# Two transformer layers on one core: first group's banks, buffers and step order changed, zero products added

## The chip, the core and the metric

The kernel runs on one core of a Trainium2 chip. The metric is the time of one execution on the device, in microseconds. The core has five engines with an instruction queue each, worked through in order: TensorE (PE, with its weight loads listed as PEld), VectorE (DVE), ScalarE (ACT), GpSimd (POOL) and SyncE (SP), which only issues DMAs here.

## What is computed

Sixteen sequences of 128 rows and 128 columns go through two layers:

```
x = x + L0_xattn(layernorm(x), ctx)      # 16 heads of 8, mask, softmax times group_prob, wo
x = x + L0_ffn(layernorm(x))             # gate/up/down 128x512, activations rounded to 8 bit, weights ternary
x = x + L1_xattn(layernorm(x), ctx)      # own layernorm, 16 heads of 64, w_out, tanh(gate)
x = x + L1_ffn(layernorm(x))             # router, top 2 of 8 experts, silu(gate)*up, down, 256 wide
```

## The kernel before

The sixteen sequences are four groups of four tiles (GB = 4). Layer 0 of group g is called "first", g here written A0 to A3; layer 1 is "second", written B0 to B3.

**First layer of a group.** `x_stats`, `x_norm`, `x_turn`, `kv`, `q` make normalised input, keys, values and queries. `k_bias`, `q_bias` (ACT) copy keys and queries out of PSUM, `k_split`, `q_split` (DVE) cut them into three bf16 parts, and `k_go`, `k_come`, `q_go`, `q_come` (SP) send the parts to DRAM and bring them back stacked, in k_st and q_st. Then follow 16 units of attention (UNITS0: tile j, four heads each): `S` (mask product and four score products, PE), `max` (DVE), `exp` (ACT), `inverse` (DVE), `weigh` (POOL, even units) or `product` (DVE, odd units), `T` (four transposes, PE), `T_in` (ACT), `O` (values, PE). The FFN works on single tiles: `gather`, `wo`, `wo_out`, `q_stats`, `q_root`, `quantise`, `q_turn`, `q_copy`, `up`, `tanh`, `gated`, `requant`, `h_turn`, `h_copy`, `down`, `out`. PARTS = (4, 1, 1, 1): group 0 goes from `wo` to `q_copy` one tile at a time, the others all four tiles at once.

**Second layer of a group.** `n1`, `n2`, `n3`, `t_turn`, `t_high`, `t_low` normalise and turn; `V` makes values (8 products). Eight chunks (C1, two heads each) follow: `K`, `Q`, `key`, `query`, `S`, `max0/1`, `exp0/1`, `inverse0/1`, `share0/1` (POOL), `T0/1`, `T_in0/1`, `O`, `attended`, `W`. Then come `x3` with its norm, router (`logits`, `shift`, `lexp`, `choose`, `c_turn`, `c_rows`, `c_go`), and sixteen expert chunks (NCH): `gate`, `up`, `tanh`, `gated`, `hidden`, `mix` (POOL), `down`, and at last `sum`, `put`.

**Weights.** Eight rounds (`high` on ACT, `low` on DVE, `keep` on SP) split the second layer's weights in two parts and write them to DRAM, from where `attn_chunk` and `expert_chunk` fetch 256 KB each. `ternary` (DVE) rounds the FFN's weights.

**What sets the order.** `schedule()` gives each step of each group a stamp, start + pace * (k * period + at), from the tables QUERY, ATTEND, FFN, CONTEXT, CHUNK, ROUTE, EXPERT and the lists FIRST_STARTS and SECOND_STARTS. Steps are sorted by stamp, and each engine issues its own steps in that order. The stamps set an order alone; an engine still waits at each step for its inputs. `Banks` gives each product a PSUM bank out of a pool (`a_pool`, `b_pool`), always the one used longest ago, and the product waits until the bank's last reader is done.

In the order before, the work stands in these stages: A0 attention; the inputs of A1 and `wo` to `quantise` of A0; A1 attention with the FFN of A0 and V of B0; chunks of B0 with the FFN of A1; experts of B0 with A2 attention; chunks of B1 with the FFN of A2; experts of B1 with A3 attention; chunks of B2 with the FFN of A3; experts of B2 with chunks of B3; experts of B3.

Of the kernel before, what the change touches and what calls it, by code (L numbers as in the profile page):

```python
# [94 lines left out]
QUERY = (
    ((1, 0, ((15203.95, "kv"), (15224.46, "x_root"), (15249.99, "x_stats"), (15276.55, "k_bias"),
      (15319.08, "x_norm"), (15329.49, "k_go"), (15342, "x_turn"), (15345.12, "q_go"), (15355.88, "k_come"),
      (15369.31, "q_come"), (15371.86, "k_split"), (15374.38, "x_copy"), (15381.71, "q"), (17091.71, "hide"),
      (17098.21, "v_out"), (69593.01, "q_split"), (69650.64, "q_bias"),)),),
    ((1, 0, ((-901.49, "kv"), (-160.42, "k_bias"), (-69.85, "x_stats"), (-59.54, "hide"), (-58.19, "x_norm"),  # L100
      (151.63, "x_root"), (242.37, "k_go"), (293.16, "v_out"), (294.42, "x_turn"), (304.26, "q"), (309.87, "k_split"),
      (341.69, "q_split"), (381.56, "k_come"), (381.95, "q_go"), (805.25, "x_copy"), (1202.92, "q_come"),
      (2549.75, "q_bias"),)),),
    ((1, 0, ((-540.27, "kv"), (-508.1, "x_stats"), (-419.73, "x_root"), (-72.71, "v_out"), (-63.96, "k_bias"),
      (10.56, "k_go"), (11.93, "q_go"), (13.26, "x_norm"), (14.55, "k_come"), (19.81, "k_split"), (25.09, "x_turn"),
      (28.16, "x_copy"), (35.7, "q"), (36.17, "q_bias"), (39.3, "hide"), (42.3, "q_split"), (44.67, "q_come"),)),),
    ((1, 0, ((-411.1, "q_go"), (-222.65, "k_go"), (-196.78, "k_come"), (-194.35, "q_come"), (-121.7, "x_root"),
# [1360 lines left out]
```

## Time and profile before

| | us |
|---|---|
| median of 3 runs | 727.99 |
| lowest, highest | 722.35, 728.34 |
| the profiled execution, its own time | 726.63 |
| its span, first to last instruction | 724.8 |
| busy: PE, DVE, ACT, POOL | 574.5, 478.3, 389.0, 248.7 |
| mean granted TensorE clock | 0.863 |

The span is what the profile's rows cover, 1.8 us less than the execution's own time. Busy shares are of the whole span; a stage has its own.

### The profile page before, as it was taken

How to read it: one execution, taken by the hardware profiler on the slowest of the kernel's cores; microseconds unless marked ns; L12 is line 12 of the kernel's file. 1: busy time of each engine (PE TensorE's matmuls, PEld its weight loads, DVE VectorE, ACT ScalarE, POOL GpSimd, SP SyncE). 2: the span in 40 equal slices, each digit the busy share in tenths (PEclk: the TensorE clock that was granted, in tenths of full speed). 3: DMA queues.
4: the chain of work that ended last, by engine and by line, in shares of the span. 5: the costliest groups of instructions: out<-in, count | busy, mean ns of one | idle time of the engine just before them, and what ended most of it. 6: DMA issues, size and time to landing. Idle time of an engine off the chain costs nothing.

```text
span 724.8 us, 12907 instructions
## 1 busy us (share of the span) xinstructions
PE 574.5 (79%) x4184; PEld 420.1 (58%) x4184; DVE 478.3 (66%) x1267; ACT 389.0 (54%) x1405; POOL 248.7 (34%) x225
## 2 busy tenths in 40 slices
PE   3079716798789479998778599997898699997787
PEld 1035402455556357776566466775676578886676
DVE  4266897877578558768676678876684864444554
ACT  1178504665667426665767346664687266563211
POOL 0044312252222117652422136563232134453064
PEclk8565755778999869999999869999999599999699
DMA  6986576000112914213132612232111033331162
GB/s 184 228 260 220 189 206 157 0 3 15 45 59 60 246 45 117 75 57 103 45 103 88 117 60 73 80 95 83 37 45 30 1 109 108 92 117 45 37 187 69
DMA packets 67953, 70.46 MB, mean 97 GB/s; under 512 B 3632, under 2 KB 50992, under 8 KB 67888
## 3 DMA queue, kind: packets, MB, share of 16 engines
q1 hardware_dynamic: 67600, 68.86, 33.8%
q10 hardware_dynamic: 288, 0.79, 0.4%
q8 instruction: 34, 0.56, 0.3%
q14 instruction: 31, 0.25, 0.1%
HBM read 53.84 MB, written 15.79 MB: 96 GB/s over the span
## 4 chain that ended last, share of the span: by engine, by line
PE 47%; DVE 22%; issue 13%; ACT 9%; POOL 6%; DMA 2%; DVEq 1%; SPq 0%; POOLq 0%; ACTq 0%
PE bank L670 7%; PE bank L661 6%; PE bank L879 5%; ACT b_p L910 5%; PE bank L663 5%; PE bank L662 5%; PE bank L754 5%; PE bank L783 3%; POOL b_p L1047 2%; PE bank L773 2%; DVE b_nm L1232 2%; PE bank L704 2%; PE bank L722 2%; PE bank L699 2%; ACT a_p L910 2%
## 5 line engine op out<-in xcount | busy, mean ns | idle before, releaser
L910 ACT ACTIVATE a_p<-bank,a_nm 128x128 f32<-128x128 f32 x256 | 90.6, 369 | 66.2 <-DVE a_nm L1228 62.6
L1047 POOL TENSOR_TENSOR b_p<-b_p,b_sum 128x512 f32<-128x512 f32 x64 | 66.5, 1043 | 153.5 <-DVE b_sum L1206 152.5
L1068 POOL TENSOR_TENSOR work<-work 128x512 f32<-128x512 f32 x64 | 81.5, 1282 | 98.2 <-DMA work<-combine_rows 66.9
L910 ACT ACTIVATE b_p<-bank,b_nm 128x128 f32<-128x128 f32 x256 | 90.5, 380 | 40.6 <-DVE b_nm L1232 40.6
L661 PE MATMUL bank<-b_t_hi,w_slot 128*128 128x512 f32 x160 | 76.2, 476 | 13.2 <-ACT b_p L910 10.3
L1053 POOL TENSOR_TENSOR a_p<-a_p,a_sum 128x512 f32<-128x512 f32 x32 | 33.6, 1051 | 123.9 <-DVE a_sum L1206 123.9
L1228 DVE TENSOR_REDUCE a_nm<-bank 128x4 f32<-128x512 f32 x64 | 43.6, 682 | 47.6 <-PE bank L704 47.6
L879 PE MATMUL bank<-downs,work 128*128 128x128 f32 x512 | 69.1, 279 | 3.1 <-POOL work L1068 3.1
L1405 DVE SCALAR_TENSOR_TENSOR work<-work,bank 128x512 f32<-128x512 f32 x64 | 43.6, 681 | 39.2 <-ACT work L1036 24.2
L879 PEld LDWEIGHTS bank<-downs,work 128*128 128x128 f32 x512 | 63.5, 191 | 8.5 <-POOL work L1068 4.0
L1036 ACT ACTIVATE work<-bank 128x512 f32<-128x512 f32 x64 | 38.4, 600 | 53.2 <-PE bank L663 41.0
L663 PE MATMUL bank<-b_t_hi,w_slot 128*128 128x512 f32 x160 | 66.4, 415 | 0.0
L662 PE MATMUL bank<-b_t_lo,w_slot 128*128 128x512 f32 x160 | 66.3, 415 | 0.0
L1232 DVE TENSOR_REDUCE b_nm<-bank 128x4 f32<-128x512 f32 x64 | 41.4, 685 | 37.0 <-PE bank L754 37.0
L670 PE MATMUL bank<-ident,a_g 128*128 128x128 f32 x256 | 49.5, 326 | 9.1 <-POOL a_g L1061 6.5
L910 ACT ACTIVATION_READ_ACCUMULATOR b_p<-bank,b_nm 128x1 f32 x256 | 56.1, 219 | 0.0
L699 PE MATMUL bank<-neg,ident_b 128*128 128x512 bf16 x64 | 30.3, 474 | 29.9 <-issue 20.6
L1410 DVE SCALAR_TENSOR_TENSOR work<-work,bank 128x512 f32<-128x512 f32 x64 | 43.8, 684 | 14.9 <-PE bank L663 13.7
L910 ACT ACTIVATION_READ_ACCUMULATOR a_p<-bank,a_nm 128x1 f32 x256 | 52.8, 206 | 0.0
L670 PE MATMUL bank<-ident,b_p 128*128 128x128 f32 x256 | 39.7, 282 | 15.3 <-POOL b_p L1047 13.8
L1222 DVE SCALAR_TENSOR_TENSOR a_g<-a_p,a_sum,gp 128x128 f32<-128x128 f32 x128 | 49.4, 446 | 0.2
L933 ACT COPY b_pT<-bank 128x512 f32<-128x512 f32 x64 | 37.5, 589 | 21.2 <-PE bank L670 20.6
...
## 6 DMA issues: line engine op xcount, KB each, us to landing
...
```

The source lines that it names most:

```text
L661: mm(dst, lh, rh, start=start, stop=False)
L662: mm(dst, lh, rl, start=False, stop=False)
L663: return mm(dst, ll, rh, start=False, stop=stop)
L670: last = nc.tensor.transpose(dst[:, of(j)], src[:, j, :], ident[:, :])
L699: mm(dst[:, :].rearrange("p (h n) -> p h n", h=HG), ident_b[:, :], neg[:, j:j + 1, :].to_broadcast([P, HG, P]), start=True, stop=False, sk ...
L879: last = mm(sums_b(g)[:, of(j)], hf[k % 4][:, of(j)], downs[:, C1 + k, :], start=k == 0 and j == 0, stop=k == NCH - 1, skip_group_check=True)
L910: last = nc.scalar.activation(p[:, n, :], src[:, of(n)], ACT.Exp, bias=nm[:, n:n + 1], accum_out=total[:, n:n + 1])
L1047: b_shared.on(nc.gpsimd.tensor_tensor(p[:, :, :], p[:, :, :], spread(b_sum[:, h % 4, :], P), ALU.mult))
L1068: b_mixed.on(nc.gpsimd.tensor_tensor(hf[n % 4], hf[n % 4], c_b[e % 2], ALU.mult))
L1222: last = stt(a_g[u % 2][:, n, :], a_p[u % 2][:, n, :], a_sum[:, u % 4, n:n + 1], gp[:, u // NHG, :], ALU.mult, ALU.mult)
L1232: b_max.on(v.tensor_reduce(b_nm[:, h % 4, :], tiles(bank_b(g, "S", h)[:, :]), AX_X, ALU.max, negate=True))
L1410: b_hidden.on(stt(h, h, 0.5, bank_b(g, "u", k)[:, :], ALU.mult, ALU.mult))
```

## The change

Bank pools of group 0 are cut apart: A0's k, q, v, xT, S and T share banks 0, 1, 3 (before 0, 1, 3, 4, 5), its gate and up products have 4 and 5, `wo`, `q_turn` and `hidden` bank 6, its values two sets in 2 and 7; B0's V takes 2 and 7 and its turned input 3. In the other groups the first layer's `hidden` moves from bank 2 to 0 and 1. Keys and queries are copied out of PSUM into k_f and a_n instead of the exponentials' buffers a_p, so that the keys of group g+1 no longer wait for the last weights of group g, and the step `kv` becomes `k` and `v`. `k_go` and `q_go` no longer wait for the last scores of the group before; `k_come` and `q_come` do. Two products of zeros (128x512) stand ahead of each of A0's scores and one ahead of each of A1's. All tables of stamps are new, which gives a new order on all engines. The steps of a tile, their operands and their counts are the same otherwise.

```diff
+IDLE_PRODUCTS = (2, 1, 0, 0)
...
-FIRST_STARTS = (((-224.059, 0.0025), (3.686, 0.2799), (462.321, 0.629)),
+FIRST_STARTS = (((-50.2756, 0.10487), (14.0682, 0.814881), (26.5905, 0.782255)),
...
-        qk_f = [flat(b) for b in a_p]
+        qk_f = [flat(a_n), sb("k_f", [P, T])]
...
+        qk_r = flat(qx)
...
-            return [("values",)] if s == "O" and k == 0 else []
+            return [("values", k // NHG)] if s == "O" and (k % NHG == 0 if PARTS[g] > 1 else k == 0) else []
...
             if kind == "values":
-                return [2]
+                return [2] if g else [2, 7]
             if kind == "hidden":
-                return [2] if g else [6]
-            if kind in ("wo", "qxT", "g", "u"):
-                return [0, 1] if g else [3, 4]
-            return [0, 1] if g else [0, 1, 3, 4, 5]
+                return [0, 1] if g else [6]
+            if kind in ("wo", "qxT"):
+                return [0, 1] if g else [6]
+            if kind in ("g", "u"):
+                return [0, 1] if g else [4, 5]
+            return [0, 1] if g else [0, 1, 3]
...
+            if kind in ("xT", "V") and g == 0:
+                return [3] if kind == "xT" else [2, 7]
...
                 if g:
-                    sp.wait_ge(a_scored.sem, a_scored.at(g - 1, UNITS0))
+                    sp.wait_ge(stack_in.sem, stack_in.at(g - 1, 4 * 16))
...
             def stacked_come(g, n, out):
                 sp.wait_ge(out.sem, out.at(g, 16 * 3))
+                if g:
+                    sp.wait_ge(a_scored.sem, a_scored.at(g - 1, UNITS0))
...
+                    for _ in range(IDLE_PRODUCTS[g]):
+                        mm(dst[:, :].rearrange("p (h n) -> p h n", h=HG), zeros[:, :],
+                           zeros[:, :].unsqueeze(1).to_broadcast([P, HG, P]), start=True, stop=True, skip_group_check=True)
...
                 elif s == "k_bias":
                     act.wait_ge(a_k.sem, a_k.at(g))
                     if g:
-                        for last in (UNITS0 - 2, UNITS0 - 1):
-                            made, count = weighted(g - 1, last)
-                            act.wait_ge(made.sem, count)
+                        act.wait_ge(a_k_split.sem, a_k_split.at(g - 1))
...
                 elif s == "x_norm":
                     wait(g, a_rstd)
+                    if g:
+                        wait(g - 1, a_q_split)
```

**The new order, shown at three places.** TensorE, attention of group 0. Before, one unit of A0 between two others (699 and 704 are `S`, 670 is `T`, 722 is `O`):

```order
L699 MATMUL bank<-neg,ident_b 128x512
L704 MATMUL bank<-k_st,q_st 128x128 x4
L670 MATMUL bank<-ident,a_g 128x128 x4
L722 MATMUL bank<-a_gT,va 32x128 x4
```

After (707 are the zero products, 709 and 714 `S`, 677 `T`, 733 `O`, 829 `q_turn` and 836 `up` of A0's tile 0, 816 the queries of A1):

```order
L677 MATMUL bank<-ident,a_g 128x128 x4
L707 MATMUL bank<-zeros 128x512 x2
L709 MATMUL bank<-neg,ident_b 128x512
L714 MATMUL bank<-k_st,q_st 128x128 x4
L829 MATMUL bank<-ident_b,qx_b 128x128
L836 MATMUL bank<-fw_g,qxT 128x512
L836 MATMUL bank<-fw_u,qxT 128x512
L816 MATMUL bank<-a_t,w_first 128x512
L733 MATMUL bank<-a_gT,va 32x128 x4
L677 MATMUL bank<-ident,a_g 128x128 x4
```

The FFN of A0's first tile and the queries of A1, which stood behind all of A0's attention, now stand between the scores of unit 10 and the values of unit 7.

VectorE, where the first `max` of group 1 (TENSOR_REDUCE a_nm) stands. Before, right behind `quantise` of A0's last tile (1297 to 1299 end it), and with `gated` and `requant` of A0's tile 0 behind (1304, 1308, 1313):

```order
L1297 TENSOR_SCALAR s_half<-mx,f_c 128x1
L1298 TENSOR_SCALAR s_up<-mx,f_c 128x1
L1299 TENSOR_TENSOR s_both<-s_half,s_up 128x1
L1228 TENSOR_REDUCE a_nm<-bank 128x4
L1304 SCALAR_TENSOR_TENSOR hid<-th,bank 128x512
L1308 SCALAR_TENSOR_TENSOR hid<-hid,s_both,bank 128x512
L1206 RECIPROCAL a_sum<-a_sum 128x4
L1228 TENSOR_REDUCE a_nm<-bank 128x4
L1313 TENSOR_REDUCE mh<-hid 128x1
```

After, behind the last tile's FFN: `n3` of B0's tile 2 (1202, 1374, 1375), its `t_low`, `out` of A0's tile 3 (1345, 1347), `n1` of B0's tile 3 (1363 to 1196), then `max` (1240):

```order
L1202 TENSOR_SCALAR b_n<-b_n,b_mv,b_rs 128x128
L1374 TENSOR_TENSOR b_n<-b_n,rows_b 128x128
L1375 TENSOR_TENSOR b_n<-b_n,rows_b 128x128
L1207 TENSOR_TENSOR b_t_lo<-bank,b_t_hi 128x128
L1345 TENSOR_SCALAR s_down<-mh,f_c 128x1
L1347 SCALAR_TENSOR_TENSOR x<-bank,s_down,x 128x128
L1363 TENSOR_TENSOR xb<-x,bo_g 128x128
L1190 BN_STATS b_stat<-x 128x6
L1193 BN_AGGR b_mv<-b_stat 128x2
L1196 TENSOR_SCALAR b_ve<-b_mv 128x1
L1240 TENSOR_REDUCE a_nm<-bank 128x4
L1202 TENSOR_SCALAR b_n<-x,b_mv,b_rs 128x128
```

So the whole FFN of A0 and all of B0's norms but the last moved ahead of A1's attention.

ScalarE, chunks of B0. Before, chunk to chunk in B1, built as in B0 (910 `exp0` and `exp1`, 939 `query`, 933 `T_in`, 945 `attended`):

```order
L910 ACTIVATE b_p,b_sum<-bank,b_nm 128x128 x8
L939 ACTIVATE qk<-bank 128x512
L933 COPY b_pT<-bank 128x512
L945 COPY attended<-bank 128x512
L933 COPY b_pT<-bank 128x512
L910 ACTIVATE b_p,b_sum<-bank,b_nm 128x128 x8
L939 ACTIVATE qk<-bank 128x512
```

After, a chunk of B0 with two units of A1 within it (923 the exponentials of either layer, a_p for A1 and b_p for B0, 983 `T_in` of A1, 946 of B0, 952 `query`, 958 `attended`):

```order
L923 ACTIVATE a_p,a_sum<-bank,a_nm 128x128 x4
L958 COPY attended<-bank 128x512
L923 ACTIVATE b_p,b_sum<-bank,b_nm 128x128 x8
L983 COPY a_gT<-bank 128x512
L952 ACTIVATE qk<-bank 128x512
L923 ACTIVATE a_p,a_sum<-bank,a_nm 128x128 x4
L946 COPY b_pT<-bank 128x512
L983 COPY a_gT<-bank 128x512
L946 COPY b_pT<-bank 128x512
L923 ACTIVATE a_p,a_sum<-bank,a_nm 128x128 x4
```

A1's attention now runs alongside the chunks of B0; the FFN of A1 moved from those chunks to the experts of B0, where its four tiles stand between the units of A2. Of the FFN of A2, tiles 2 and 3 end behind B1's `x3` instead of ahead of it. SP's `keep` of rounds 6 and 7 now stands behind A1's `k_come`, and A1's `q_go` and `q_come` behind both and behind the six chunk fetches that follow the last round.

## Rows read from the trace of the kernel before

**Rows 1.** Windows by stage: busy us (instructions) of each engine, granted clock, DMA share, GB/s

```profile
38.90:83.00 44.10, 38.16 (x274) 20.25 (x273) 31.87 (x79) 36.04 (x150) 20.89 (x16) 0.62 0.63 211
83.00:114.10 31.10, 9.62 (x42) 5.55 (x38) 25.04 (x99) 4.38 (x12) 3.22 (x5) 0.60 0.85 222
114.10:171.10 57.00, 45.19 (x306) 25.23 (x306) 47.36 (x146) 38.88 (x159) 22.81 (x24) 0.71 0.11 27
171.10:247.20 76.10, 62.76 (x533) 45.97 (x531) 53.60 (x151) 49.08 (x178) 18.68 (x18) 0.96 0.31 86
247.20:269.40 22.20, 12.15 (x44) 9.48 (x44) 11.32 (x37) 4.12 (x12) 1.03 (x2) 0.62 0.39 83
269.40:335.00 65.60, 63.34 (x487) 46.04 (x486) 50.87 (x121) 42.73 (x162) 40.77 (x34) 1.00 0.24 72
565.00:667.00 102.00, 96.39 (x701) 80.80 (x701) 54.20 (x133) 55.37 (x188) 39.76 (x35) 0.92 0.28 84
```

**Rows 2.** Windows within A0's attention, columns as in rows 1

```profile
48.00:55.00 7.00, 5.16 (x54) 2.77 (x54) 5.81 (x14) 6.03 (x28) 3.13 (x3) 0.99 0.60 178
55.00:77.00 22.00, 21.78 (x139) 11.48 (x139) 14.04 (x36) 18.66 (x78) 10.47 (x8) 0.50 0.61 209
```

**Rows 3.** Timeline: A0's last stacked load and its first score product; start us, us

```profile
28.25 1.25 SPq L598 DMA_DIRECT2D q_st<-q_stacked  x2
...
37.81 0.59 PE L699 MATMUL bank<-neg,ident_b 128*128 128x512 bf16 x1 [19.19 <-issue]
```

**Rows 4.** Timeline, DVE: `quantise` of A0's tile 0 and of tile 1 begin

```profile
100.75 0.34 DVE L1190 TENSOR_SCALAR qx<-x,q_mv,q_rs 128x128 f32<-128x128 f32 x1
...
103.19 0.34 DVE L1190 TENSOR_SCALAR qx<-x,q_mv,q_rs 128x128 f32<-128x128 f32 x1
```

**Rows 5.** Timeline, DVE: A1 units, `requant`, `gated`, `product`, norms

```profile
117.04 0.68 DVE L1313 TENSOR_REDUCE mh<-hid 128x1 f32<-128x512 f32 x1
...
120.12 0.17 DVE L1206 RECIPROCAL a_sum<-a_sum 128x4 f32<-128x4 f32 x1
...
120.79 0.68 DVE L1304 SCALAR_TENSOR_TENSOR hid<-th,bank 128x512 f32<-128x512 f32 x1
...
122.17 1.14 DVE L1222 SCALAR_TENSOR_TENSOR a_g<-a_p,a_sum,gp 128x128 f32<-128x128 f32 x4
...
165.80 0.34 DVE L1190 TENSOR_SCALAR b_n<-x,b_mv,b_rs 128x128 f32<-128x128 f32 x1
...
167.74 0.17 DVE L1206 RECIPROCAL a_sum<-a_sum 128x4 f32<-128x4 f32 x1
```

**Rows 6.** Timeline, ACT: `exp` of a unit begins, `T_in` behind it

```profile
43.91 0.37 ACT L910 ACTIVATE a_p<-bank,a_nm 128x128 f32<-128x128 f32 x1 [0.52 <-POOL a_g L1061]
...
45.29 0.60 ACT L971 COPY a_gT<-bank 128x512 f32<-128x512 f32 x1
```

**Rows 7.** Timeline, PE: `S` of two chunks of B1 in turn

```profile
348.45 1.16 PE L754 MATMUL bank<-qk 64*128 64x128 f32 x16
...
355.46 1.16 PE L754 MATMUL bank<-qk 64*128 64x128 f32 x16
```

**Rows 8.** Timeline, PE, full clock: `O` and `W`, gate and up, `down`

```profile
606.39 1.09 PE L773 MATMUL bank<-b_pT,v 128*64 128x128 f32 x16
...
608.33 0.48 PE L661 MATMUL bank<-b_t_hi,w_slot 128*128 128x512 f32 x1
...
609.80 1.05 PE L879 MATMUL bank<-downs,work 128*128 128x128 f32 x8
```

**Rows 9.** Timeline, PE, full clock: `T` of a unit of A2, `down` behind its `S`

```profile
300.56 0.60 PE L670 MATMUL bank<-ident,a_g 128*128 128x128 f32 x4
...
301.63 1.16 PE L879 MATMUL bank<-downs,work 128*128 128x128 f32 x8
```

**Rows 10.** Timeline, POOL: the first `mix` of B0's experts

```profile
269.38 2.50 POOL L1068 TENSOR_TENSOR work<-work 128x512 f32<-128x512 f32 x2 [19.52 <-DMA work<-combine_rows]
```

**Rows 11.** Timeline, DVE: a `product` of A2 while POOL works

```profile
325.62 2.43 DVE L1222 SCALAR_TENSOR_TENSOR a_g<-a_p,a_sum,gp 128x128 f32<-128x128 f32 x4
```

More of the change, by code:

```diff
@@ L95 @@
 QUERY = (
[L96 to L107, printed above, removed]
[L108 to L109 removed]
+    ((1, 0, ((-33.54, "x_stats"), (-33.472, "k_split"), (-27.19, "k_bias"), (-6.67, "k"), (-5.33, "x_root"),
+      (-4.41, "x_norm"), (3.78, "v"), (3.88, "x_turn"), (12.23, "k_go"), (12.91, "k_come"), (18.36, "q_go"),
+      (47.54, "q"), (166.79, "v_out"), (170.4, "hide"), (170.548, "q_split"), (237.92, "x_copy"), (286.04, "q_bias"),
+      (357.17, "q_come"),)),),
@@ L110 @@
+    ((1, 0, ((-720.3, "k_go"), (-710.24, "q_go"), (-632.26, "x_root"), (-549.61, "k"), (-245.78, "k_come"),
+      (-243.83, "q_come"), (-127.96, "x_stats"), (1.07, "x_norm"), (4.85, "k_bias"), (8.48, "x_copy"),
+      (9.09, "x_turn"), (9.51, "hide"), (11.91, "k_split"), (16.03, "q"), (16.21, "q_split"), (16.57, "q_bias"),
+      (46.96, "v"), (49.81, "v_out"),)),),
 )
 ATTEND = (
-    ((UNITS0, 3.555, ((-646.39, "weigh"), (-6.27, "S"), (-3.16, "max"), (0.18, "exp"), (2.88, "inverse"),
-      (4.15, "product"), (4.69, "T"), (7.65, "T_in"), (11.47, "O"),)), (1, 0, ((-16.77, "next_inputs"),
-      (110.75, "next_gp"),)),),
@@ new lines @@
+    ((PARTS, 6.758, ((-19.74, "gather"), (-11.78, "wo"), (-4.5, "wo_out"), (3.04, "q_stats"), (5.93, "quantise"),
+      (5.99, "q_turn"), (6.72, "q_copy"), (21.5, "q_root"),)), (GB, 9.165, ((9.662, "up"), (10.62, "tanh"),
+      (11.15, "gated"), (13.09, "requant"), (15.44, "h_turn"), (16.3, "h_copy"), (16.59, "down"), (17.45, "out"),)),),
+    ((PARTS, 13.122, ((-6.042, "gather"), (-1.52, "wo"), (3.26, "wo_out"), (3.8, "q_stats"), (5.59, "quantise"),
+      (6.76, "q_turn"), (7.38, "q_root"), (18.63, "q_copy"),)), (GB, 12.205, ((20.96, "tanh"), (22.12, "up"),
+      (24.34, "gated"), (28.84, "requant"), (30.4, "h_copy"), (30.59, "h_turn"), (32.52, "out"), (32.6, "down"),)),),
@@ L137 @@
+    ((PARTS, 18.739, ((-32.83, "q_root"), (-17.27, "gather"), (-3.9, "wo_out"), (-3.45, "wo"), (-0.25, "q_stats"),
+      (4.8, "quantise"), (7.84, "q_copy"), (8.1, "q_turn"),)), (GB, 12.748, ((8.16, "up"), (9.96, "tanh"),
+      (10.01, "gated"), (13.71, "requant"), (16.77, "h_turn"), (18.54, "h_copy"), (18.67, "down"), (20.64, "out"),)),),
 )
 CONTEXT = (
-    ((1, 0, ((-1780.46, "c_high"), (-231.22, "c_low"),)), (PARTS, 7.78, ((-30.23, "n1"), (-19.27, "n2"),
-      (-14.5, "n1_root"), (-6.36, "n2_root"), (-3.59, "n3"), (4.4, "t_high"), (5.18, "t_turn"), (34.33, "t_low"),)),
-      (2 * GB, 3.22, ((-20.07, "V"), (-17.24, "v_in"),)),),
```

187 lines of the change are left out of this document (100 added, 87 removed), and 30 rows, old and new, of tables (CHUNK, SECOND_STARTS).

## The prediction

> **What bounds the kernel now.** Start with the windows by stage [rows 1] and read in each row which engine is near its length. From 269.4 to 335 (experts of B0, attention of A2) TensorE is busy 63.3 of 65.6 us at full clock; from 565 to 667 (experts of B2, chunks of B3) 96.4 of 102. These stages, where two groups share the core, are full. The early ones are not. From 83 to 114.1 only VectorE works (25.0 of 31.1), on the inputs of A1 and on `quantise` of A0, and TensorE has 9.6. From 171.1 to 247.2 (chunks of B0) TensorE has 62.8 of 76.1 and ScalarE 49.1; nothing there is full, and the timeline shows why: `S` of one chunk starts 7.0 us after that of the one before [rows 7], because `S`, `max`, two `exp`, `share`, `T` follow each other and the next `S` stands behind the last `T`. From 247.2 to 269.4 the router runs as one chain, TensorE 12.2 of 22.2, until the first `mix` at 269.4 [rows 1, 10]. The change redistributes this: it puts the latency-bound chunks of B0 beside A1's attention, and fills A0's attention with A0's FFN.
>
> **Start.** The first score of A0 waits for the stacked queries: the load is issued at 28.25, the product starts at 37.81 [rows 3]. Now 0.79 MB of FFN weights go ahead of this traffic, while the key parts are cut before `x_norm` and so leave earlier. I set the two against each other at 0 to +2 us. Two zero products stand ahead of the first score, within the same 2. `ternary` moves into this wait and costs nothing as long as DVE is idle there. First `max` of A0: 41 instead of 39.
>
> **A0's attention with two tiles of its FFN.** The template is the stage 114.1 to 171.1, which has the same contents but for a few: 16 units, four tiles of `gated`, `requant`, `out`, four tiles of norms, in 57.0 us with DVE busy 47.4 [rows 1]. The prices: `requant` 3.1 (117.04 to 120.12), `gated` 1.4 (120.79 to 122.17), `n2` with `n3` 1.9 (165.80 to 167.74) and `n1` by its like 0.9 [rows 5]; `quantise` 2.4 [rows 4], with `wo_out` and `q_stats` some 3.4; `out`, not among the rows, I set at 0.4. From 47.4 go two tiles of `gated` and `requant` (9.0), three `out` (1.2) and three tiles of norms (8.4), and in come two tiles of `wo_out` to `quantise` (6.8), five `low` and the inputs of A1. The last two are bounded by the stages that hold them: A0's attention alone is 31.9 of DVE for the same units and six or seven `low`, and 83 to 114.1 is 25.0, of which about 5 are `x_stats`, `x_norm` and `k_split`. With 1.1 a `low` (the difference of those 31.9 to the template's share for units) that is 47.4 - 9.0 - 1.2 - 8.4 + 6.8 + 5.5 + 5 = 46.1, so again about 57. TensorE gives the same figure another way. Its 22.0 us from 55 to 77 are busy 21.8 at half clock [rows 2], 2.7 us a unit; six products of 512 columns take 1.47 at full clock (608.33 to 609.80 [rows 8]), so two zero products some 1.0 at half clock. 16 x (2.7 + 1.0) = 59. I take 58, and the stage ends at 99. `k_bias` of A1 can run inside it because it now has a buffer of its own.
>
> Here a rule of the Trainium skill weighs in (TensorE: Matmul & The Clock Gate, Part 1: The HAM clock gate): the clock is set by how busy TensorE has lately been, and sustained activity gives the full rate. By it the zero products buy 2.4 GHz. The row speaks against it: busy 21.8 of 22.0 and still granted 0.50, while 48 to 55, at 5.2 of 7.0, had 0.99 [rows 2]. By the rule TensorE would need about half of the 59 and VectorE would decide alone, at the same 57; by the row both bind. The sum needs neither.
>
> **The tail before A1's first `max`.** On DVE that `max` now stands behind `out` of A0's tile 3 and `n1` of B0's tile 3. After the last `product` of A0 there remain: two tiles of `wo_out` to `quantise` (6.8), two of `gated` and `requant` (9.0), three `out` (1.2), norms of tiles 1 to 3 without the last `n2` and `n3` (6.5), and one `low`, `q_split`, `hide`, `v_out` (4.6, their part of the 25.0 [rows 1]): 28. Near the end nothing is left to put between `requant`, `h_turn`, `h_copy`, `down`, `out`, nor between `q_stats`, `q_root` and `quantise`; four or five such gaps of about 1.2 add 5 or 6. So 34, and A1 starts at 133. SP's queue gives nearly the same: `keep` of round 7 follows the last `low`, then six chunk fetches, then `q_go`, `q_come`, and the stacked load takes 9.6 from issue to first score [rows 3]; with the writes ahead that is 31 to 33. Before, the same point lay at 114.1, but A0's FFN and V were still to come: they are now done. V's eight products hide under this tail.
>
> **A1's attention with the chunks of B0.** Per chunk and two units. ScalarE: `exp` 1.4, `T_in` 0.6 [rows 6]; a unit 2.0, a chunk two of these and `query`, `attended` at 0.6 each, 5.2; together 9.2. TensorE at full clock: `O` and `W` 1.9, `K` and `Q` 1.5 (as gate and up) [rows 8], `S` 1.1 [rows 7], two `T` 0.9, so 5.4; a unit `T` and `S` 1.1 [rows 9], `O` 0.4, its zero product 0.2: 1.7 each; together 8.8. The latency of B's own chain, 7.0 [rows 7], lies below both. ScalarE is the bound: 9.2, and in order with waits 9.6. Ten us until B0's first `S`, 8 x 9.6 = 77, and 3 to drain: 90, so `x3` comes at 223 instead of about 246.5. Gain here: 23.5. The precedent that such pairing can fill an engine is 565 to 667 [rows 1].
>
> **Experts of B0.** A1's FFN is now here. On the router's chain DVE first does `wo_out`, `q_stats`, `quantise` (about 7 for four tiles) and `gated`, `requant`; the chain leaves half of DVE free (11.3 of 22.2 [rows 1]), and I charge 4. In the stage proper DVE was busy 50.9 of 65.6 and TensorE 63.3; there come 3 x 4.9 = 15 on DVE and 4 on TensorE. POOL works 40.8 of 65.6 here, and beside it DVE is slower: a `product` takes 2.4 us in place of 1.1 [rows 11, 5]. With 15 grown to 19 DVE is at 70, TensorE at 67; two near-full queues that wait for each other, with `hidden` now in the two banks of S and T: 75 instead of 65.6. Loss here: 4 + 9.4 = 13.4.
>
> **Later stages.** Two tiles of A2's FFN leave the latency-bound chunks of B1 (gain 3) for the router's chain behind it (loss 1). A3 and B2, B3 keep their stages; stamps moved by single steps I set at 0, with 3 either way. The zero products are none there.
>
> **Sum.** -23.5 + 13.4 - 2 = -12.1 on 726.6, the profiled execution: 714.5. The median of the three runs is 1.4 above that execution, or 0.2%. I say 715.
>
> **Rivals.** *The merged stage and the A0 stage run closer to their bounds* (ScalarE at 9.2 a chunk, no gaps in the tail, experts at 70): 3 + 5 + 5 more, and the start at 0, gives 700: the likeliest error on this side. For it: the full stages of rows 1. *The two chains lock*, so that a chunk with two units takes the chain's 7.0 plus the units' exponentials and copies in its way, 4.0, so 11.0 and more: 8 x 1.4 = 11 more, 726. For it: S of B0 stands behind T of A1 on TensorE, in a strict order. *The zero products cost and don't raise the clock*, in gaps where TensorE decides: about half of the 16 units, at 3.7 against the 2.7 of before where VectorE has no FFN work in between, 8 more: 723. Then the change doesn't do what those products are for. *Slower:* A1's attention waits for the serial tail of A0's FFN. Three banks for S and T, and PE waiting in order for `q_copy` behind `q_turn`, and for `h_copy`, halt A0's units while each tile passes; if DVE then fills only 73% of the stage (its share in rows 1 before the change, 31.9 of 44.1, is 72%) in place of the template's 83%, the stage takes 63, and the tail, whose gaps grow alike, 40; with the experts at 80: 5 + 6 + 5 + the 2 of the zero products, about 733, and with the locked chains 744. It decides from the point where A1's first `max` comes after 145, 12 later than I have it.
>
> **How the numbers follow.** Forecast (706 to 720) 0.42; closer to the bounds (690 to 706) 0.20; zero products or locked chains (720 to 733) 0.22; the slow tail (above 733) 0.16. A measurement of this kernel tells about 1% from no change, 7 us. Below 720.7: 0.42 + 0.20 and a little of the third case, 0.63; 720.7 to 735.3: the rest of it, 0.21; above: 0.16. Leaving out a tenth on either side gives 694 to 738.
>
> **What would show it.** First `max` of A0 near 41, of A1 near 133; `S` of neighbouring chunks of B0 9.6 apart with ScalarE above 90%; `x3` of B0 near 223, the first `mix` near 250, experts of B0 over by 325; from there the distance to the old kernel stays within 4 us. The prediction is wrong if A1 starts after 140, if the chunks take 11, or if the experts' stage grows by more than 15.

## The result: some 0.6% faster, less than forecast

Over 20 runs of each kernel the median went from 727.47 us (719.29 to 731.11) to 719.91 us (716.73 to 725.27). These medians stand 1.0% apart; the ratio on record, taken over fast runs alone, is 0.9941, with a 95% interval of 0.9918 to 0.9965: faster, but by less than the 1% that I had set as the bound, and about a third of the 1.7% forecast. The same kernel measured once more (a_again below) gave 0.9973 with an interval of 0.9939 to 1.0007, so the gain is small and its size is not sharp. The profiled execution took 716.73 us with a span of 714.8, against 726.63 and 724.8 before; of its 20 runs it is the fastest, so stage by stage the trace shows 10.0 us of gain where the medians show 7.6.

The trace of the changed kernel by stage, in windows as in [rows 1], each cut where `x3` or `sum` of a group begins on VectorE (the first at A1's first `max`):

```profile
39.70:99.00 59.30, 41.32 (x320) 21.56 (x320) 50.31 (x153) 40.55 (x162) 23.88 (x21) 0.87 0.52 153
99.00:128.50 29.50, 17.72 (x90) 10.84 (x84) 24.45 (x91) 9.09 (x19) 3.37 (x6) 0.67 0.89 251
128.50:217.50 89.00, 76.72 (x729) 54.05 (x729) 53.73 (x136) 72.26 (x309) 37.31 (x35) 0.94 0.13 39
217.50:241.90 24.40, 12.88 (x63) 8.92 (x62) 21.41 (x76) 4.70 (x9) 2.02 (x3) 0.72 0.77 172
241.90:315.90 74.00, 66.55 (x496) 47.03 (x498) 58.58 (x152) 44.41 (x161) 39.55 (x33) 1.00 0.27 80
315.90:394.90 79.00, 63.16 (x526) 47.59 (x525) 44.66 (x125) 49.48 (x182) 20.45 (x20) 0.94 0.38 101
394.90:487.40 92.50, 79.08 (x563) 57.18 (x565) 67.87 (x179) 50.32 (x177) 42.20 (x35) 0.89 0.26 72
487.40:558.40 71.00, 56.15 (x481) 42.95 (x483) 43.54 (x113) 46.05 (x170) 17.48 (x17) 0.95 0.12 35
558.40:655.30 96.90, 90.28 (x687) 76.64 (x688) 53.01 (x133) 54.59 (x188) 39.78 (x35) 0.96 0.25 74
655.30:711.40 56.10, 45.88 (x257) 38.60 (x256) 30.26 (x64) 10.53 (x19) 21.25 (x17) 0.91 0.40 113
```

They are: A0's attention with its FFN and the tail up to A1's first `max` (two rows), B0's chunks with A1's attention, B0's router, B0's experts, B1's chunks, B1's experts, B2's chunks, B2's experts with B3's chunks, and B3's experts up to `sum`. The lengths of before are cut at the same events.

The lengths side by side, in us; the parentheses give the time up to which it runs in either trace:

| stage | before | after | change | forecast |
|---|---|---|---|---|
| to `x3` of B0, from 39.5 (246.5, 217.5) | 207.0 | 178.0 | -29.0 | -23.5 |
| B0's router and experts (333.9, 315.9) | 87.4 | 98.4 | +11.0 | +13.4 |
| B1's chunks (409.5, 394.9) | 75.6 | 79.0 | +3.4 | -3 |
| B1's router and experts (497.1, 487.4) | 87.6 | 92.5 | +4.9 | +1 |
| B2's chunks (562.5, 558.4) | 65.4 | 71.0 | +5.6 | 0 |
| B2's router and experts, B3's chunks (661.8, 655.3) | 99.3 | 96.9 | -2.4 | 0 |
| the rest of the span (724.8, 714.8) | 63.0 | 59.5 | -3.5 | 0 |

By the end of B0's experts the changed kernel is 18.0 us ahead, 8 more than forecast. By `x3` of B2 it is 4.1 ahead: three stages gave back 13.9 us. The question for the runs is what costs them. The 11.0 us that B0's experts lost were forecast (13.4), and no run takes them apart.

### The profile page after: what moved, and what is told of

Its sections match the earlier page's. It is cut to its first block, busy times and chain, and to the rows that moved or that the text cites. A ratio compares the mean times of both kernels' runs of the same rounds, so it can differ in the third digit from the quotient of the medians.

```text
span 714.8 us, 13027 instructions
## 1 busy us (share of the span) xinstructions
PE 559.8 (78%) x4219; PEld 410.8 (57%) x4232; DVE 468.6 (66%) x1267; ACT 388.4 (54%) x1405; POOL 248.5 (35%) x225
## 4 chain that ended last, share of the span: by engine, by line
PE 43%; DVE 25%; ACT 10%; issue 7%; POOL 6%; DMA 6%; DVEq 1%; SPq 1%; another core or an unknown queue 0%; POOLq 0%; ACTq 0%
PE bank L892 7%; PE bank L677 6%; PE bank L668 5%; PE bank L670 4%; PE bank L669 4%; ACT b_p L923 4%; PE bank L765 4%; ACT a_p L923 3%; POOL b_p L1059 3%; PE bank L784 3%; PE bank L794 2%; DMA w_slot<-chunks_in_parts 2%; PE bank L714 2%; DVE a_nm L1240 2%; PE bank L733 2%
## 5 line engine op out<-in xcount | busy, mean ns | idle before, releaser
L1059 POOL TENSOR_TENSOR b_p<-b_p,b_sum 128x512 f32<-128x512 f32 x64 | 66.3, 1042 | 161.9 <-DVE b_sum L1218 161.8
L1080 POOL TENSOR_TENSOR work<-work 128x512 f32<-128x512 f32 x64 | 82.3, 1293 | 98.4 <-DMA work<-combine_rows 50.5
L669 PE MATMUL bank<-b_t_lo,w_slot 128*128 128x512 f32 x160 | 65.4, 409 | 0.0
L923 ACT ACTIVATION_READ_ACCUMULATOR b_p<-bank,b_nm 128x1 f32 x256 | 58.4, 228 | 0.0
L923 ACT ACTIVATION_READ_ACCUMULATOR a_p<-bank,a_nm 128x1 f32 x256 | 54.4, 213 | 0.0
L983 ACT COPY a_gT<-bank 128x512 f32<-128x512 f32 x64 | 38.7, 604 | 21.7 <-PE bank L677 11.6
L946 ACT COPY b_pT<-bank 128x512 f32<-128x512 f32 x64 | 38.3, 602 | 21.4 <-PE bank L677 21.2
L677 PE MATMUL bank<-ident,a_g 128*128 128x128 f32 x256 | 42.6, 291 | 8.4 <-POOL a_g L1073 4.9
L677 PEld LDWEIGHTS bank<-ident,b_p 128*128 128x128 f32 x256 | 29.9, 145 | 28.1 <-issue 17.6
```

Source lines behind the costliest of these rows:

```text
L669: mm(dst, lh, rl, start=False, stop=False)
L677: last = nc.tensor.transpose(dst[:, of(j)], src[:, j, :], ident[:, :])
L923: last = nc.scalar.activation(p[:, n, :], src[:, of(n)], ACT.Exp, bias=nm[:, n:n + 1], accum_out=total[:, n:n + 1])
L1059: b_shared.on(nc.gpsimd.tensor_tensor(p[:, :, :], p[:, :, :], spread(b_sum[:, h % 4, :], P), ALU.mult))
L1080: b_mixed.on(nc.gpsimd.tensor_tensor(hf[n % 4], hf[n % 4], c_b[e % 2], ALU.mult))
```

## The experiments

Three theories stood for the 13.9 us. **Order**: the new stamps of B1 and B2 themselves. **Bank**: `hidden` of A1 to A3 shares banks 0 and 1, so the next tile waits for `out`. **Place**: whatever comes early is lost later to other waits, whatever the order.

In each of the 18 runs a kernel was measured beside the kernel before; ratios are to it, on the same chip, with their 95% interval. a_again and h2_again are second measurements of `after` and `h2_mid_old`. Since the granted clock differs from one profiled execution to the next, the lengths of stages are given with it (us at clock), and a stage is judged over several profiles.

| kernel | ratio [95%] | median us | to `x3` of B0 | B0 experts | B1 chunks | B1 experts | B2 chunks | B2 experts | to `sum` of B3 |
|---|---|---|---|---|---|---|---|---|---|
| before | 1 | | 207.0@0.76 | 87.4@0.90 | 75.6@0.95 | 87.6@0.90 | 65.4@0.97 | 99.3@0.91 | 59.6 |
| after | 0.9941 [0.9918, 0.9965] | 719.91 | 178.0@0.88 | 98.4@0.93 | 79.0@0.94 | 92.5@0.89 | 71.0@0.95 | 96.9@0.96 | 56.1 |
| a_again | 0.9973 [0.9939, 1.0007] | 720.79 | 179.6@0.87 | 99.8@0.91 | 77.7@0.98 | 92.1@0.91 | 73.4@0.90 | 96.9@0.97 | 56.2 |
| h2_mid_old | 0.9817 [0.9771, 0.9863] | 710.13 | 179.9@0.87 | 99.7@0.91 | 77.4@1.00 | 86.2@0.94 | 66.9@0.95 | 97.1@0.96 | 56.8 |
| h2_again | 0.988 [0.984, 0.9919] | 713.46 | 181.5@0.84 | 99.8@0.91 | 80.1@0.94 | 87.5@0.90 | 66.2@0.90 | 96.6@0.96 | 56.6 |
| h6_h2_no_zeros | 0.981 [0.9777, 0.9843] | 708.61 | 176.3@0.79 | 100.1@0.90 | 80.0@0.94 | 86.3@0.92 | 67.6@0.95 | 97.1@0.96 | 56.7 |
| h1_late_old | 0.9876 [0.9842, 0.9909] | 713.25 | 179.9@0.87 | 99.7@0.91 | 77.5@1.00 | 86.2@0.94 | 66.3@0.92 | 99.5@0.91 | 58.3 |
| h5_b1_old | 0.9904 [0.9868, 0.994] | 716.74 | 180.5@0.85 | 100.1@0.90 | 81.0@0.92 | 87.6@0.90 | 70.6@0.95 | 96.7@0.96 | 56.2 |
| h4_b2_old | 0.991 [0.9873, 0.9946] | 716.54 | 179.7@0.85 | 99.7@0.91 | 77.7@0.98 | 92.3@0.91 | 66.9@0.95 | 99.4@0.95 | 56.1 |
| p1_bank_a3 | 0.9976 [0.9944, 1.0007] | 720.70 | 181.6@0.85 | 98.3@0.93 | 78.5@0.96 | 92.1@0.91 | 73.4@0.90 | 96.8@0.97 | 56.5 |
| z0_no_zeros | 0.9931 [0.99, 0.9961] | 716.37 | 175.9@0.84 | 98.4@0.93 | 78.4@0.96 | 92.0@0.91 | 73.4@0.90 | 96.9@0.97 | 56.5 |
| z2_before_zeros | 1.0007 [0.9975, 1.0039] | 721.58 | 207.3@0.85 | 86.5@0.90 | 75.6@0.95 | 86.5@0.94 | 66.2@0.92 | 99.6@0.91 | 58.6 |

The kernels whose names begin with m and r stand further down.

**The old order in the middle.** The steps of both kernels are the same set, so a plan can be put together from parts. Part 0 is all up to B0's experts and A2's attention; part 1 A2's FFN, A3's inputs and attention and B1; part 2 A3's FFN and B2's chunks; part 3 the rest. Where the old order of a group's FFN stands, its `hidden` must be in bank 2.

```diff
+PARTS_FROM = (1, 0, 0, 1)
 def schedule():
+    new, old = order_of(NEW), order_of(OLD)
+    return [o for n, which in enumerate(PARTS_FROM) for o in (old, new)[which] if part_of_run(*o) == n]
...
             if kind == "hidden":
-                return [0, 1] if g else [6]
+                return ([6], [0, 1], [2], [2])[g]
```

h5_b1_old has (1, 0, 1, 1), h4_b2_old (1, 1, 0, 1), h1_late_old (1, 0, 0, 0).

> The changed kernel with the old stamps for the middle of the run: A2's FFN, A3's inputs and attention, all of B1 (chunks, router, experts), B2's context, A3's FFN and B2's chunks; new stamps up to A2's attention and from B2's router on. `hidden` of A2 and A3 is back in bank 2, which the old order needs. The changed kernel's stages from the end of B0's experts to `x3` of B2 took 242.5 us where the old ones took 228.6. Theory 1 (the new order of these stages costs the 14 us): the stages take 229 again, and the kernel about 720 - 14 = 706. Theory 2 (the bank of `hidden` costs them): also about 706 here, so only the run with the bank alone tells it from theory 1. Theory 3 (what the early stages gained is lost later whatever the order, because the loads and the shared engines are late by then): within 3 us of the changed kernel, 717 to 720.

> As the changed kernel, but old stamps for A2's FFN, A3's inputs and attention and all of B1 and B2's context alone, with `hidden` of A2 in bank 2. Theory 1: the chunks of B1 take 75.6 in place of 79.0 and the experts 87.6 in place of 92.5, so about 720 - 8 = 712. Theory 3: 718 to 721.

> As the changed kernel, but old stamps for A3's FFN and B2's chunks alone, with `hidden` of A3 in bank 2. Theory 1: this stage takes 65.4 in place of 71.0, so about 720 - 5.6 = 714 or 715, less what the experts behind it give back (they had gained 2.4). Theory 2: the same 714 or 715. Theory 3: 718 to 721.

Measured: 710.13, 716.74 and 716.54 us, where the order theory gave 706, 712 and 714.5. h2_mid_old is the fastest but one of all kernels here and beats both originals. Measured once more (h2_again) it took 713.46, 7.3 us less than a_again on the same chip, not 10; against p1_bank_a3 below, which has the changed order and ran on the chip of h2_mid_old, the difference is 10.6. Its stages from B0's experts on:

```profile
319.10:396.50 77.40, 59.49 (x534) 44.29 (x536) 52.82 (x144) 50.62 (x184) 21.01 (x20) 1.00 0.39 100
396.50:482.70 86.20, 77.64 (x556) 55.90 (x557) 66.71 (x161) 47.69 (x175) 42.07 (x35) 0.94 0.30 77
482.70:549.60 66.90, 56.16 (x480) 43.31 (x482) 42.80 (x113) 45.82 (x170) 17.66 (x17) 0.95 0.15 41
```

The three stages take 230.5 us together, where 229 were expected and the changed kernel took 242.5. B1's experts are 86.2 long again, B2's chunks 66.9. The pattern holds in all profiles behind the new early part: B1's experts take 86.2 to 87.6 in the old order (seven profiles) and 91.9 to 93.7 in the new one (eleven), B2's chunks 66.2 to 67.6 (five) and 70.3 to 73.4 (six), with the ranges apart. So **place** falls for these two stages, which make 10.5 of the 13.9 us, and what was put back in h2_mid_old, the order together with the bank of `hidden`, is their cause. Place does not fall for B1's chunks: there the old order takes 77.4 to 82.2 behind the new early part, the new one 76.3 to 79.0, so nothing comes back, and h5_b1_old gave 3 us instead of 8.

B1's two stages have to be read together, since the new order carries two tiles of A2's FFN from the chunks over to the router and the experts. At the same granted clock its chunks are about 1 us shorter (76.3 against 77.4 and 77.5 at 1.00, 79.0 against 80.0 and 80.1 at 0.94), its experts 5 to 6 longer. In sum the new order costs some 4 to 5 us in B1.

**The bank alone.** The changed kernel with `hidden` of A3 in bank 2:

```diff
-                return [0, 1] if g else [6]
+                return ([6], [0, 1], [0, 1], [2])[g]
```

> The changed kernel with one place moved: `hidden` of A3 in bank 2, as before the change, in place of banks 0 and 1; its order is untouched. Theory 1 (order): within 1.5 us of the changed kernel, 718 to 721, and the chunks of B2 stay at 71 us. Theory 2 (bank: `up` of one tile waits for `out` of the one before): B2's chunks take 65 to 66 us, 714 or 715 in all.

720.70 us, B2's chunks 73.4, as in a_again. The **bank** theory falls for this stage, and with it B2's loss is the order's. For A1 and A2 the bank alone wasn't tried. In h2_mid_old and h5_b1_old the bank of A2's `hidden` moved together with the order, so for B1's experts the two causes are not told apart.

**The late part.**

> As h2_mid_old, but with the old stamps to the end: B2's router and experts and all of B3 too, so that only the stages up to the end of B0's experts are new. The new order had gained 2.4 us in B2's experts and 2.3 behind them; if that is the order's own work, this kernel is 4 to 5 us slower than h2_mid_old, a ratio of 0.988 to 0.99. If it was only the hand-over from a slower stage: the same as h2_mid_old within 1.5 us.

713.25 us, 3.1 more than h2_mid_old, on another chip. The stages say it more surely: B2's experts 99.5 against 97.1, the end 58.3 against 56.8. B2's experts alone would not settle it, since h4_b2_old, with the new late order, took 99.4 too. The two stages together do: 152.9 to 156.1 us in all seventeen profiles with the new late order, 157.8 to 158.9 in the three with the old one (before, z2_before_zeros, h1_late_old). The new order gains some 4 us here, a little less than in the table of stages.

**The zero products**, taken from the changed kernel and from the old middle, and put into the kernel before:

```diff
-IDLE_PRODUCTS = (2, 1, 0, 0)
+IDLE_PRODUCTS = (0, 0, 0, 0)
```

> The changed kernel without its zero products (2 ahead of each score of A0, 1 of A1); nothing else differs, and the result is the same. If they hold the clock up (it was granted 0.84 from 55 to 77 us, against 0.50 before the change), A0's attention is granted about 0.5 again: TensorE's work from 39.7 to 91.5 us doubles in time, the 16th maximum comes at 97 or later in place of 91.5, and the kernel is at 725 to 730. If they only cost (my rival), the 16th maximum comes 2 to 5 us earlier and the kernel is at 715 to 718. If A0's own FFN products raised the clock and the zero ones lie in idle time: 719 to 721.

> The kernel before with the same zero products put ahead of the scores of A0 (2) and A1 (1), and nothing else. If they raise the clock, A0's units go from 2.7 us to 2.2 or less (the rate of ScalarE and DMA), the 16th maximum of A0 from 75.4 to 68 or 70, and the kernel is 5 us faster than before. If they only cost and the clock stays at 0.50, a unit takes 3.7 and the kernel is 5 to 10 us slower. If both cancel: within 2 us of before.

> The kernel with the old middle (h2_mid_old) and without the zero products of A0 and A1. Theory: the zero products only cost here, as their removal brought `x3` of B0 2 us earlier in the changed kernel; so 2 us below h2_mid_old, a ratio of 0.978 to 0.981 to the kernel before. Rival (the clock they hold up is worth as much as they cost): 0.981 to 0.983.

716.37, 721.58 and 708.61 us. In windows of A0's attention, the changed kernel with them, then without:

```profile
55.00:77.00 22.00, 15.93 (x121) 8.67 (x122) 19.12 (x57) 15.22 (x60) 5.68 (x6) 0.84 0.50 156
77.00:92.00 15.00, 10.74 (x90) 5.86 (x92) 14.14 (x49) 10.05 (x41) 8.14 (x8) 0.89 0.26 80
```

```profile
55.00:77.00 22.00, 15.53 (x116) 8.99 (x117) 18.75 (x58) 13.86 (x54) 6.13 (x6) 0.77 0.50 156
77.00:92.00 15.00, 11.15 (x74) 6.30 (x75) 14.12 (x48) 10.72 (x45) 8.31 (x9) 0.55 0.26 81
```

and the kernel before with them, where [rows 2] has 0.50 and 21.78 busy:

```profile
55.00:77.00 22.00, 17.47 (x168) 8.93 (x166) 15.21 (x39) 20.36 (x87) 12.95 (x10) 1.00 0.59 208
```

They do raise the clock: in the old order from 0.50 to 1.00, in the changed one from 0.55 to 0.89 in the second window (0.86 to 0.96 in the sixteen profiles with them, 0.55 and 0.61 in the two without). In the first window the changed order has 0.77 and 0.68 without them, so part of the rise from the 0.50 of before comes from elsewhere. By the rule weighed in the prediction (the Trainium skill, TensorE: Matmul & The Clock Gate, Part 1: The HAM clock gate) sustained activity gives the full rate; z2_before_zeros agrees with it. The row of before, 21.78 of 22.0 us busy at 0.50, stays against it as long as activity is taken to be the busy share of the trace.

In the kernel before, the clock made A0's units faster: 33.2 us from first to 16th `max` instead of 36.4, with ScalarE busy 29.7 of the 33.2. Yet A1's first `max` came at 113.1 instead of 114.1, and the kernel was no faster (1.0007; 5 us were expected). Its chain that ended last shows what took over in between. A1's keys and queries go to DRAM and back ahead of that `max`, columns start us, us:

```profile
89.26 3.53 DMA k_stacked<-k
...
95.31 8.42 DMA q_stacked<-q
103.74 5.07 DMA q_st<-q_stacked
```

In the changed order TensorE doesn't end last in A0's attention: VectorE is busy 43.2 of the 52 us with the zero products and without, and the 16th `max` comes 51.8 and 51.9 us behind the first. `x3` of B0 comes 2.1 us sooner without them (3.6 in the old middle; 215.4 and 215.8 against 217.5 to 221.1 in the sixteen others). Two places pay. The first `max` of A0 stands behind two of them (38.7 without, 39.7 with). And in the chunks of B0 the clock is at 1.00 either way and TensorE is nearly full; from the first `max` of the first chunk to that of the eighth, with them, then without:

```profile
142.60:207.10 64.50, 61.37 (x609) 43.79 (x609) 41.59 (x103) 59.32 (x258) 30.41 (x28) 1.00 0.05 14
```

```profile
141.90:204.80 62.90, 58.80 (x595) 43.03 (x595) 41.80 (x102) 59.21 (x258) 30.37 (x28) 1.00 0.06 14
```

So the one ahead of each of A1's scores costs 1.6 us and gives nothing. Zero products for A0 alone were not tried, in neither order. In the whole kernel's ratio none of this is resolved (0.9931 against 0.9941, and 0.981 against 0.9817).

**The combine weights of B1.** In the changed kernel's chain that ended last, behind `choose` of B1 (ended by `cw`), in order of time; start us, us:

```profile
410.15 0.07 DVE cw L1419
...
410.26 0.69 DVE hid L1325
...
411.00 0.61 PE bank L709
411.61 0.55 PE bank L714 x4
...
412.19 0.70 DVE a_nm L1240
...
414.42 0.13 ACT c_rows L1043
...
414.56 1.38 DMA combine_rows<-c_rows
...
415.95 5.69 DMA work<-combine_rows
```

A3's first S waits for a bank that A2's `gated` frees, and `c_turn` and `c_rows` stand behind it: 410.22 to 414.42 before the weights leave for GpSimd. So I moved both ahead:

```diff
+    plan.remove(("second", 1, ("c_rows", 0)))
+    plan.insert(plan.index(("first", 3, ("exp", 0))), ("second", 1, ("c_rows", 0)))
+    plan.remove(("second", 1, ("c_turn", 0)))
+    plan.insert(plan.index(("first", 3, ("S", 0))), ("second", 1, ("c_turn", 0)))
```

> The changed kernel with two steps of B1's router moved: `c_turn` ahead of A3's first S on TensorE, `c_rows` ahead of A3's first `exp` on ScalarE. They had waited 3.8 us (410.26 to 414.30) behind A3's first S, which needs a bank that A2's `gated` frees. The combine weights then reach GpSimd 3.7 us earlier, the first `mix` of B1 at 418 in place of 421.7. If that path decides: B1's experts end 3 to 4 us earlier, 716 to 717. If VectorE's and TensorE's own work decides in this stage (A2's last tile stands in it): within 1.5 us of the changed kernel, 718 to 721.

721.76 us, ratio 1.0013 [0.9979, 1.0048]. The first `mix` came 24.8 us behind `x3` instead of 26.8, 2.0 sooner where 3.7 were expected, and the stage took 93.7. The path of the weights was on the chain as drawn, and shortening it bought nothing. What is left as a cause is A2's two last tiles, which stand in the router and in A3's first units: from `x3` to A3's first `max` 17.3 us, against 14.5 before and 14.7 in h2_mid_old, and from there to the 16th 65.0, against 62.6 and 60.8. That is argued from where the time stands; no run moved these tiles alone.

**B2's chunks, neighbour by neighbour.** The trace of the changed kernel shows on VectorE, columns start us, us:

```profile
517.10 1.29 DVE L1244 TENSOR_REDUCE b_nm<-bank 128x4 f32<-128x512 f32 x2 [0.95 <-PE bank L765]
518.30 0.68 DVE L1334 TENSOR_REDUCE mh<-hid 128x1 f32<-128x512 f32 x1
...
520.57 0.43 DVE L1343 TENSOR_SCALAR hq<-hid 128x512 bf16<-128x512 f32 x1
520.91 0.17 DVE L1218 RECIPROCAL b_sum<-b_sum 128x4 f32<-128x4 f32 x1
```

`requant` stands between `max` and `inverse`; the first half of `exp` had ended at 519.4, and `inverse`, which lets `share`, `T` and the next S go, came at 520.91. In the old order (h2_mid_old) the 1.4 us of `gated` fill exactly that place, and `requant` the wait for the next S:

```profile
510.74 1.29 DVE L1401 TENSOR_REDUCE b_nm<-bank 128x4 f32<-128x512 f32 x2 [0.42 <-PE bank L922]
511.94 0.68 DVE L1482 SCALAR_TENSOR_TENSOR hid<-th,bank 128x512 f32<-128x512 f32 x1
...
513.32 0.17 DVE L1375 RECIPROCAL b_sum<-b_sum 128x4 f32<-128x4 f32 x1
...
514.55 0.65 DVE L1491 TENSOR_REDUCE mh<-hid 128x1 f32<-128x512 f32 x1
...
517.65 0.69 DVE L1401 TENSOR_REDUCE b_nm<-bank 128x4 f32<-128x512 f32 x1 [0.42 <-PE bank L922]
```

On ScalarE, in the changed order, `attended` and A3's `tanh` or `h_copy` stand between the two `exp`. Both were tried from either side, five kernels out of the changed one and two out of h2_mid_old; the edits are of this form:

```diff
+    for n in range(1, 2 * C1, 2):
+        plan.remove(("second", 2, ("exp", n)))
+        plan.insert(plan.index(("second", 2, ("exp", n - 1))) + 1, ("second", 2, ("exp", n)))
```

(m1); in r2 and m4 ("attended", n - 1) is put behind ("exp", 2 * n) and behind ("exp", 2 * n + 1); in r1 each ("requant", n) behind ("max", 2 * pair + 1), with the next ("gated", n + 1), three in all, ahead of ("max", 2 * pair); in m3 requant, h_turn, h_copy, down and out of tiles 1 and 3 half a chunk later; in m5 attended as in m4 and ("W", n) behind ("S", n + 2); m6 is m3 and m5.

> The changed kernel; on ScalarE alone, in B2's chunks, the second `exp` of each chunk stands directly behind the first, as before the change; between them had stood `attended` of an earlier chunk and `tanh` or `h_copy` of A3, some 0.6 us each. Theory 1a (these two lie on the chain S, max, exp, share, T, S): the chunks of B2 go from 7.4 to 8.4 us back to 7 or a little over, the stage from 71 to 66 us, the kernel to 715 or 716. Rival 1b (the places of A3's steps on TensorE or VectorE make the chunks long): within 1.5 us of the changed kernel, 718 to 721.

> The kernel with the old middle (h2_mid_old, B2's chunks at 6.9 us and their stage at 66.9), in which on VectorE alone each of A3's four `requant` (2.6 us) changes places with the next `gated` (1.4 us): `requant` now stands between a chunk's second `max` and its first `inverse`, `gated` where `requant` had been, behind the last `inverse` and ahead of the next `max`. This is where the changed kernel has `requant` of tiles 1 and 3. Theory 1c (what stands between `max` and `inverse` has only the first half of `exp` as cover, 1.4 us; `inverse` releases `share`, `T` and the next S): four chunks take some 1.2 us more each, the stage 71 to 72, the kernel 4 to 5 us more than h2_mid_old's 710. Rival (VectorE's order is not what counts, it idles in both places): within 1.5 us of h2_mid_old.

> The kernel with the old middle (h2_mid_old), in which on ScalarE alone `attended` of the chunk before stands between the two `exp` of each of B2's chunks 1 to 7, as in the changed kernel. Theory 1a (it lies on the chain, 0.5 us a chunk): the stage takes 66.9 + 3.5, the kernel 3 to 4 us more than h2_mid_old. If the chain goes through VectorE and GpSimd instead (1c), or `attended` does what it must early: within 1 us of h2_mid_old.

> The changed kernel once more, as the base of the three runs beside it on the same chip: a ratio of 0.992 to 0.997 to the kernel before, and B2's chunks at 71 us. If the stages differ from chip to chip, these numbers show by how much.

> The kernel with the old middle once more (h2_mid_old), on the chip of the changed kernel: 10 us less than it, as from different chips (710.1 to 719.9), if the chips agree; the stages of B1 and B2 tell how much of that is the granted clock.

> The changed kernel with two tiles of A3 moved by half a chunk of B2: `requant` of tiles 1 and 3 stands behind the last `inverse` of its chunk, no longer between `max` and the first `inverse`; `h_turn`, `h_copy`, `down` and `out` of these tiles follow behind the next S, T_in and max. Theory 1c: two chunks lose the 1.5 us by which `inverse` was late (520.91 in place of 519.4), and T is no longer behind `h_turn`; the stage goes from 71 to 67 or 68 us, the kernel 3 to 4 us below the changed one. Rival: the last two tiles come later and the tail behind the chunks grows as much, no change.

> The changed kernel; on ScalarE in B2's chunks only `attended` moves, from between the two `exp` to behind the second one; `tanh` and `h_copy` of A3 stay between them. If `attended` costs here what it cost in the old order (3.4 us of the stage in r2), the stage goes from 71 to 67 or 68. If m1 failed because `attended` came later (W and with it the rest of TensorE's queue stand behind it), the stage grows again, to 74 or more.

> The changed kernel; in B2's chunks `attended` stands behind the second `exp` on ScalarE and, on TensorE, W of an earlier chunk behind the next S in place of ahead of T. Alone the first half made the stage longer (74.6 in m4, against 71.0 and 73.4 in the two profiles of the changed kernel). If W and attended lie on the chain only through each other: 71 goes to 68 (0.5 us a chunk), the kernel 3 us below the changed one, a ratio of 0.99 to 0.994. If A3's h_turn, down and requant decide: 70 to 73, a ratio of 0.994 to 0.998.

> As m5_w_behind_s, and `requant`, `h_turn`, `h_copy`, `down` and `out` of A3's tiles 1 and 3 moved half a chunk later, as in m3_requant_out (70.9 us for the stage by itself). If the two causes add: 66 to 68 us, near the 66.9 of the old order, the kernel 4 us below the changed one. If neither is the cause: 70 us or more.

| kernel | from | ratio [95%] | median us | B2 chunks |
|---|---|---|---|---|
| r1_requant_between | h2_mid_old | 0.9987 [0.9948, 1.0026] | 722.65 | 78.1@0.91 |
| r2_attended_between | h2_mid_old | 0.9885 [0.9849, 0.9922] | 714.75 | 70.3@0.95 |
| m1_exp_pairs | after | 1.0075 [1.0043, 1.0107] | 726.17 | 78.4@0.93 |
| m4_attended_behind | after | 1.0041 [1.0013, 1.007] | 726.81 | 74.6@0.98 |
| m3_requant_out | after | 0.9967 [0.9932, 1.0002] | 720.70 | 70.9@0.98 |
| m5_w_behind_s | after | 1.0034 [1.0001, 1.0068] | 722.75 | 74.5@0.93 |
| m6_both | after | 1.0005 [0.9976, 1.0033] | 722.37 | 71.7@0.93 |

Out of the old order each step that was moved cost what it was charged with, or more, in the stage's time: `attended` between the `exp` 3.4 us (expected 3.5), the exchanged `requant` 11.2 (expected 5; 2.8 a tile). In the kernel's ratio the first is not resolved (0.9885, where h2_again has 0.988), the second is. The chain of r1_requant_between runs through them, from `max` over `requant` to `inverse` and `share`:

```profile
515.64 1.20 DVE b_nm L1410 x2
516.84 0.60 DVE mh L1500
...
519.03 0.04 DVE hq L1509
...
519.37 0.18 DVE b_sum L1384
...
519.62 1.05 POOL b_p L1225
```

Out of the new order no such step gave anything back beyond the stage's own spread (70.3 to 73.4), and three made it longer: m4 and m5 to some 74.5, and m1_exp_pairs by 7.4 us where 5 of gain were expected. Its chain suggests why. `attended` now ends late, W (L800) waits for it on TensorE, and `h_turn` (L847) of A3 stands behind W:

```profile
522.37 1.62 ACT b_p L929 x9
523.99 0.48 ACT attended L964
...
524.52 1.16 PE bank L800 x8
525.67 0.24 PE bank L847 x4
```

In the changed order W and `h_turn` stand ahead of the chain's own `T` on TensorE, so `attended` and `h_copy` have to be early on ScalarE. With W moved too (m5) the chain goes through yet another step of A3, `out`, which waits for `down` ahead of `inverse`:

```profile
515.67 0.25 PE bank L857 x4
...
516.03 0.35 DVE x L1358
516.38 0.09 DVE b_sum L1229
...
516.54 1.05 POOL b_p L1070
```

I read this as orders of four queues that fit each other, where a step that looks late on one of them is there for another; the runs agree with it but don't prove it. That the order of this stage costs some 5 us is shown (five profiles against six; about 4 at clock 0.95, 7 at 0.90). Which step of it is not: theories 1a and 1c hold in the old order and fall in the new one. This stays open.

## Why the forecast failed

I said 715 (694 to 738); the median is 719.91, inside, but the gain is 0.6% where 1.7% was forecast with 0.63 on "faster by over 1%".

- **Start**: 41 forecast, first `max` of A0 at 39.68, 0.7 us later than before. z0_no_zeros has it at 38.7: the two zero products cost 1.0, the weights ahead nothing. Right within the bounds.
- **A0's attention and tail**: 58 and 34 forecast, A1's first `max` at 133. It came at 128.5 (59.3 to 99.0 and 29.5 more in the windows above): 1.3 of the 4.5 us is the start, 3.2 the stage and its tail. VectorE was busy 85% in the first window, as the template had it. The second sum, TensorE at half clock, did not hold: the clock was 0.87, and z0_no_zeros took the same time.
- **B0's chunks**: 90 forecast, 89.0 measured. A chunk took 9.2 us (`max` at 142.6 and 207.1, seven apart), 9.6 forecast; the first `max` of B0 came 14.1 us behind A1's, where 10 were set up to the first `S`. In the chunks themselves ScalarE was busy 92% and TensorE 95% [the row 142.60:207.10 above], so TensorE, 8.8 a chunk as forecast, was the fuller of the two, and not ScalarE alone the bound. The 7.0 us of [rows 7] are one pair of chunks of B1; over all eight, B0's stood 8.0 apart before. It changes nothing here, since both lie below 9.2. The two steps ahead and this one make the 5.5 us by which the gain up to `x3` (29.0) is above the forecast.
- **B0's experts**: router 27 and stage 75 forecast; 24.4 and 74.0. The 4 us charged to the router were 2.6 too many. TensorE was at 66.6 where 67 was forecast, but VectorE at 58.6 where I had 70 (more of its work lay in the router, 21.4 us against 11.3 before), so the stage's 75 rests on a sum that was half right.
- **The step that failed is, under "Later stages", "stamps moved by single steps I set at 0, with 3 either way"**, and with it "Two tiles of A2's FFN leave the latency-bound chunks of B1 (gain 3) for the router's chain behind it (loss 1)". Together -2 was forecast; measured +3.4, +4.9, +5.6, then -2.4 and -3.5, in sum +8.0. At the same clock the gain of 3 was about 1, the loss of 1 was 5 to 6. The kernels with the old order in the middle show that undoing it is worth 7 to 11 us (7.3, 7.8 and 10.6 between kernels on one chip, the second without zero products); with it undone the forecast would have been too high (710.13 and 713.46). The sign that I had given for this, a distance to the old kernel that stays within 4 us from B0's experts on, did not hold: it went from 18.0 to 4.1 and ended at 10.0. I had read these stages' contents, which hardly change, and not their order, although the change puts A3's steps at other places between `max`, `inverse`, `T` and S.
- **Luck**: the part up to the end of B0's experts was 8 us better than forecast, the rest 10 us worse. That the median lies only 5 us above 715 is these two errors against each other.
- **Rivals**: the zero products raise the clock and buy nothing; "the two chains lock" and the slow tail didn't come. B1's chunks lose 2 to 3 us in either order, for a cause that stays open. The old order there took 77.4 us at clock 1.00 with TensorE busy 59.49 [the first row of h2_mid_old above] and 82.2 at 0.90 with 66.97, in r2_attended_between:

```profile
317.60:399.80 82.20, 66.97 (x538) 50.24 (x536) 52.88 (x145) 50.83 (x184) 21.02 (x20) 0.90 0.37 96
```

What sends the clock down in this stage, in one profile and not in another of the same order, stays open.
